# The last modulation row (gb): its sum over the rows of the slab moved from TensorE to VectorE, with one float32 matmul of ones a slab

**Profiler page.** How to read it: one execution, slowest core, us unless ns; L and a number is a source line. 1 busy time by engine, 2 the same in 40 slices (tenths; PEclk the granted TensorE clock), 3 DMA queues, 4 the chain that set the end, 5 groups by cost and what they waited for, 6 DMA issues and landing times.

```text
span 3164.7 us, 39297 instructions; the slowest of 8 cores (3140.3 to 3164.7 us)
## 1 busy us (share of the span) xinstructions
PE 2925.3 (92%) x15064; PEld 1387.7 (44%) x15064; DVE 935.4 (30%) x1873; ACT 608.5 (19%) x1158; POOL 158.7 (5%) x144
## 2 busy tenths in 40 slices
PE   1268799999989999999999998999999999999999
PEld 0134355554544444444444443444444444444444
DVE  3341687777766531111111101111111111101111
ACT  0012166766633331101000000000101010000000
POOL 1000200000000000000000000000000000000000
PEclk8589899999999999999999999999999999999999
DMA  9738445336734766548578369645544536634663
GB/s 176 145 93 94 54 59 77 54 55 90 128 104 146 159 109 66 41 33 75 54 68 74 35 111 104 87 76 67 44 37 35 45 28 53 49 32 63 90 83 78
DMA packets 259013, 242.81 MB, mean 77 GB/s; under 512 B 6032, under 2 KB 235536, under 8 KB 252432
## 3 DMA queue, kind: packets, MB, share of 16 engines
q0 software_dynamic: 227728, 146.91, 49.7%
q1 hardware_dynamic: 31104, 93.39, 9.2%
HBM read 500.42 MB, written 37.75 MB: 170 GB/s over the span
## 4 chain that ended last, share of the span: by engine, by line
PE 84%; DMA 8%; DVE 5%; issue 2%; ACT 1%; DVEq 0%; SPq 0%; ACTq 0%; POOLq 0%
PE PSf L750 21%; PE PSf L742 21%; PE PSf L787 20%; PE PSf L622 6%; PE PSf L613 5%; DMA xs<-x 4%; PE PSf L716 2%; PE PSf L701 2%; PE PSf L679 1%; DMA wb<-wmod 1%; DMA d<-dw 1%; PE PSf L597 1%; DVE bn L817 1%; PE PSf L567 1%; DMA sah<-wmod 1%
## 5 line engine op out<-in xcount | busy, mean ns | idle before, releaser
L742 PE MATMUL PSf<-h2b,gu 128*128 128x512 bf16 x3072 | 694.4, 379 | 0.0
L750 PE MATMUL PSf<-h2b,gu 128*128 128x512 bf16 x3072 | 694.4, 379 | 0.0
L787 PE MATMUL PSf<-d,fuse 128*128 128x512 fp8e4 x3072 | 665.7, 380 | 16.1 <-DMA d<-dw 13.8
L1047 DVE SCALAR_TENSOR_TENSOR fuse<-PSf,gsus,sy 128x512 bf16<-128x512 f32 x192 | 144.2, 751 | 1168.9 <-PE PSf L750 1167.1
L787 PEld LDWEIGHTS PSf<-d,fuse 128*128 128x128 bf16 x3072 | 300.9, 98 | 381.0 <-issue 20.5
L750 PEld LDWEIGHTS PSf<-h2b,gu 128*128 128x128 fp8e4 x3072 | 300.6, 98 | 362.4
L742 PEld LDWEIGHTS PSf<-h2b,gu 128*128 128x128 fp8e4 x3072 | 300.2, 98 | 360.6
L1198 ACT ACTIVATE sy<-PSf,gsus 128x512 bf16<-128x512 f32 x192 | 131.9, 687 | 1514.7 <-PE PSf L742 1514.7
L622 PE MATMUL PSf<-wos,at 128*128 128x512 bf16 x1024 | 231.6, 384 | 0.0
L1070 DVE TENSOR_TENSOR yt<-PSf,gb_b 128x512 f32<-128x512 f32 x64 | 44.3, 692 | 578.3 <-PE PSf L787 557.5
L1001 DVE TENSOR_REDUCE negmax<-PSf 128x1 f32<-128x640 f32 (+4 forms) x256 | 188.5, 736 | 60.2 <-PE PSf L689 58.1
(11 more groups left out here) (90 smaller groups left out, 1606.5 us busy)
## 6 DMA issues: line engine op xcount, KB each, us to landing
wb<-wmod POOLq DMA_DIRECT2D x12, 2048.0 KB, 20.7
gu<-gw POOLq DMA_DIRECT2D x24, 1024.0 KB, 18.2
gu<-uw POOLq DMA_DIRECT2D x24, 1024.0 KB, 28.9
d<-dw POOLq DMA_DIRECT2D x48, 512.0 KB, 9.7
xs<-x SPq DMA_DIRECT2D x16, 1024.0 KB, 9.7
x1c<-x SPq DMA_DIRECT2D x16, 1024.0 KB, 7.3
x1s<-x1c SPq DMA_DIRECT2D x16, 1024.0 KB, 4.9
yx<-x1s SPq DMA_DIRECT2D x64, 256.0 KB, 4.2
```

Source lines behind the costliest of these rows:

```text
L742: mm = e.matmul(bank(g % 2 * 2), gu8[:, p % 2, 0, kc, mi * 128:(mi + 1) * 128], h2b[tt][:, kc, :], start=(kc == 0), stop=(kc == 15))
L750: mm = e.matmul(bank(g % 2 * 2 + 1), gu8[:, p % 2, 1, kc, mi * 128:(mi + 1) * 128], h2b[tt][:, kc, :], start=(kc == 0), stop=(kc == 15))
L787: mm = e.matmul(bank(tc), fuse[:, m, tc * 128:(tc + 1) * 128], d8[g % 8][:, mi, :], start=(m == 0), stop=(m == NM - 1))
L1047: e.scalar_tensor_tensor(fuse[:, m, tt * 512:(tt + 1) * 512], bank(g % 2 * 2 + 1), gsus[:, 48 + m:49 + m], sy[:, g % 2, :], ALU.mult, ALU. ...
```

**Timings so far.**

| | us |
|---|---|
| median of 3 runs | 3165.82 |
| the three runs | 3159.64, 3165.82, 3418.23 |
| the profiled execution: its own time | 3166.25 |
| its span, slowest core (fastest core) | 3164.7 (3140.3) |
| PE busy | 2925.3 (92%) |
| DVE busy | 935.4 (30%) |
| ACT busy | 608.5 (19%) |
| chain that ended last: PE, DMA, DVE | 84%, 8%, 5% |

**Reference program.**

```python
mod = (_silu(L0_c) @ L0_wmod).reshape(L0_c.shape[0], 6, 1, -1)
sa, ca, ga, sb, cb, gb = (mod[:, 0], mod[:, 1], mod[:, 2], mod[:, 3], mod[:, 4], mod[:, 5])
ga = (2 * (ga >= 0) - 1) * jnp.maximum(jnp.abs(ga), 0.25)
gb = (2 * (gb >= 0) - 1) * jnp.maximum(jnp.abs(gb), 0.25)
h = _layernorm(x, axis=-1) * (1 + ca) + sa
x = x + ga * _L0_attn_ref(h, ...)      # local attention, 16 heads, 4 KV heads, window 512
h = _layernorm(x, axis=-1) * (1 + cb) + sb
x = x + gb * _L0_ffn_ref(h, ...)       # fp8 weights: down(silu(gate(h)) * up(h)), inner width 6144
return x
```

**Change tried.** VectorE now multiplies each of the 16 row blocks of a slab with its column of `silu(c)` (`csil`, one number a partition) and adds them up in the float32 tile `gacc`, four blocks behind each of four units (52 to 55, 62 to 65, ...). Behind the units 56, 66, 76 and 86 TensorE sums `gacc` over the partitions by one float32 matmul with a tile of ones, and what VectorE does to the row then follows there. The next `ws` slab is loaded when `gacc` of the one before is done. `gacc` and `ones` lie where `csib` lay, which isn't made a second time. The diff, without the declarations of the semaphores `one_ok` and `gb_ac`, which take the place of `c_rep2`:

```diff
-FF_MOD = {52: 0, 62: 1, 72: 2, 82: 3}
+FF_ACC = {52 + 10 * s + i: (s, i) for s in range(4) for i in range(4)}
+FF_MOD = {56: 0, 66: 1, 76: 2, 86: 3}
...
+    gacc = sb("gacc", [128, 512], F32, O_C)
+    ones = sb("ones", [128, 128], F32, O_C + 2048)
...
             if p in (8, 9, 10):
-                e.wait_ge(gb_mm, p - 7)
+                e.wait_ge(gb_ac, p - 7)
                 load_gb(p - 7)
...
                 if f == 0 and u in FF_MOD:
                     s = FF_MOD[u]
-                    e.wait_ge(d_ws, 16 * (s + 1))
                     e.wait_ge(l2_ev, 64)
-                    e.wait_ge(c_rep2, 1)
-                    for kc in range(16):
-                        mm = e.matmul(bank(4 + s), csib[:, kc, :], ws[:, kc, :],
-                                      start=(kc == 0), stop=(kc == 15))
-                    mm.then_inc(gb_mm, 1)
+                    e.wait_ge(one_ok, 1)
+                    e.wait_ge(gb_ac, s + 1)
+                    e.matmul(bank(4 + s), ones[:, :], gacc[:, :], start=True,
+                             stop=True).then_inc(gb_mm, 1)
...
-        replicate(csib, csil, c_rep2)
+        e.memset(ones[:, :], 1.0).then_inc(one_ok, 1)
...
+                if f == 0 and u in FF_ACC:
+                    s, i = FF_ACC[u]
+                    if i == 0:
+                        e.wait_ge(d_ws, 16 * (s + 1))
+                        if s > 0:
+                            e.wait_ge(gb_mm, s)
+                    for kc in range(4 * i, 4 * i + 4):
+                        settle()
+                        if kc == 0:
+                            mark(e.tensor_scalar(gacc[:, :], ws[:, 0, :],
+                                                 csil[:, 0:1], None, ALU.mult))
+                        elif kc < 15:
+                            mark(e.scalar_tensor_tensor(
+                                gacc[:, :], ws[:, kc, :], csil[:, kc:kc + 1],
+                                gacc[:, :], ALU.mult, ALU.add))
+                        else:
+                            e.scalar_tensor_tensor(
+                                gacc[:, :], ws[:, kc, :], csil[:, kc:kc + 1],
+                                gacc[:, :], ALU.mult, ALU.add).then_inc(gb_ac, 1)
```

More of the change, by code:

```diff
@@ L295, in build @@
     ga_ok = sem("ga_ok")
-    c_rep2 = sem("c_rep2")
+    one_ok = sem("one_ok")
+    gb_ac = sem("gb_ac")
     gg_mm = sem("gg_mm")
```

**Effect.** Change in run time: -0.46%.

| | before | after |
|---|---|---|
| median, us | 3165.64 | 3148.70 |
| lowest, us | 3159.64 | 3146.23 |
| ratio, 95% interval | | 0.9954 [0.9939, 0.9969] |
| profiled execution: its own time / its span, us | 3166.25 / 3164.7 | 3147.50 / 3146.0 |
| mean granted clock, core by core | 0.971 to 0.975 | 0.971 to 0.974 |

The kernel is faster by 0.46%, 14.5 us of 3163, with 10 to 19 us inside the interval.

A forecast was written before the change was run, and what follows sets the result against it. The prediction took TensorE to bound the first gate and up pass: 13.8 us of matmuls removed, 4 us added, net about 10 us, so 3163 less 10 gives 3153 us, range 3142 to 3164.

The forecast's parts named there:

- TensorE bounds the stage, so what leaves it leaves the end: First pass over gate and up: TensorE has no idle time, so time removed from it comes off the kernel's end.
- 13.8 us are removed, four float32 matmuls are added at about 1.0 us each, net 10 us: TensorE, first gate and up pass: four blocks of 16 bf16 matmuls go, float32 ones cost 4 us; net bounds 7 and 13.
- 64 VectorE operations fit into its idle gaps: VectorE ahead of its fuse operations: four new operations take 3.2 us of a 6.2 us gap, so they cost nothing.
- The third slab lands about 2 us after VectorE wants it: Slab loads, asked for later and up to 41 us to land: the third is about 2 us late, which is absorbed.
- The first five down slabs are asked for later, but in time: Down loads: asked for 28 us later than at 1726 us, with room before down begins at about 1816 us.
- A base of 3163 us less 10 gives 3153 us: Whole kernel: two of three earlier runs lie at 3160 and 3166 us; 3163 less 10 gives 3153 us.

**Why the prediction was right, and in what it was not.**

The main cause, outright: in the first gate and up stage TensorE has no idle time, and the change takes 10.4 us of matmuls out of it. The stage, from the first gate to the first down matmul, went from 681.7 to 671.3 us on all eight cores, and with the new float32 matmul made four times a slab, which puts 10.3 us back, it was 681.6 us again. Its 16 float32 matmuls of 0.86 us are the same 13.8 us as the 64 bf16 ones before, and that the stage came back within 0.1 us leaves next to nothing for what else changed, such as the second copy of `silu(c)` that VectorE no longer makes.

- *TensorE bounds the stage, so what leaves it leaves the end.* Right. With one bf16 matmul a slab left of 16, and VectorE doing nothing new, the stage shrank by 13.0 us for 60 matmuls.
- *13.8 us are removed, four float32 matmuls are added at about 1.0 us each, net 10 us.* (The 1.0 us was an estimate between 0.22 and 1.7 us.) Right in mechanism, slightly mis-sized in one term: a float32 matmul of 128x512 takes 0.86 us of TensorE, four times the 0.216 us of a bf16 one. 13.8 - 3.4 = 10.4 us. The Trainium skill (FP8 and Floating Point Precision, section TensorE Precision Notes) says that true FP32 takes four passes through the array. The trace agrees in the total, 0.86 against 0.216 us, though it shows them as two instructions of 0.43 us each.
- *64 VectorE operations fit into its idle gaps.* Right. Four of them take 3.3 us of a gap of 6.2 us (0.75 us each, 0.85 us from start to start, where the forecast took 0.69 and 0.8 us). With 60 of the 64 left out, the stage stayed at 671.3 us.
- *The third slab lands about 2 us after VectorE wants it.* Wrong, at no cost: it landed 22 us ahead of its use. The forecast took the 41 us to landing from loads that were issued right behind a pair of gate and up slabs. Asked for later, the third slab came 17 us behind such a pair, and the fourth with nothing else on the way. For these loads (issues by line: engine, count, size, us to landing) the kernel after shows, from 1590 to 1640 and from 1660 to 1700 us, the third and the fourth slab:

```profile
ws<-wmod POOLq DMA_DIRECT2D x1, 2048.0 KB, 23.3
gu<-gw POOLq DMA_DIRECT2D x1, 1024.0 KB, 18.2
...
```

```profile
ws<-wmod POOLq DMA_DIRECT2D x1, 2048.0 KB, 14.9
...
```

and in its timeline the third slab's issue and VectorE's first use of it:

```profile
1592.44 1.14 POOL L497 DMA_DIRECT2D ws<-wmod  x1 [15.79 <-DVE gacc L1071]
```

```profile
1637.59 0.48 DVE L1064 TENSOR_SCALAR gacc<-ws,csil 128x512 f32<-128x512 bf16 x1
```

It landed at 1592.4 + 23.3 = 1615.7 us, 22 us ahead of its use, and no wait for a slab stands in the waits of either engine in this stretch. The landing time is most of the miss but not all of it: the load was asked for 45 us ahead of its use, where the forecast comes to 39 us, so that even with 41 us to landing it would have been 4 us early.

- *The first five down slabs are asked for later, but in time.* Right. They were issued from 1735.8 to 1739.2 us and took at most 30.7 us, to 1770 us; down began at 1798.5 us, after a wait of 1.11 us for the last fuse, as before the change. The 28 us by which the forecast put them off were counted in units; from the first gate matmul the issue came 17 us later (608.6 us behind it against 591.4), as the stage had lost 10.4 us by then. The issue of these five loads in GpSimd's timeline of the kernel after:

```profile
1735.77 4.38 POOL L491 DMA_DIRECT2D d<-dw  x5 [46.75 <-PE PSf L772]
```

the time to landing of these five:

```profile
DMA to landing us min/median/max: 10.4/22.3/30.7
```

and its timeline where down begins:

```profile
1797.50 0.75 DVE L1051 SCALAR_TENSOR_TENSOR fuse<-PSf,gsus,sy 128x512 bf16<-128x512 f32 x1 [6.16 <-PE PSf L756]
...
1798.50 1.67 PE L791 MATMUL PSf<-d,fuse 128*128 128x512 fp8e4 x7 [1.11 <-DVE fuse L1051]
```

- *A base of 3163 us less 10 gives 3153 us.* Measured 3148.7 us, 14.5 us less. The base was the weak term: it was taken as a property of the kernel, but the part of the kernel ahead of the change differs from profile to profile of one kernel. In the first profile of the kernel before it was 1126.5 us in the mean of the cores, and in a second one of the same kernel 1119.3 us; after the change 1120.9 us. So the first two profiles differ by 5.6 us there, which the second profile of the kernel before shows is not the change's. The times of whole runs say the same: the kernel before, near 3163 us in the first comparison, had a median of 3155.4 us when the pair was timed once more, and the kernel after went only from 3148.7 to 3146.4 us. The ratio of that second comparison is 0.9966 [0.9948, 0.9984], 10.7 us. So the 4 us over 10.4 did not come back, and no stage that the change touches holds them; both intervals hold 10.4 us, and neither is narrow enough to leave out the other's ratio by itself. Whether the launch, the chip or something else made the first base longer stays open. The mechanism gave 10.4 us of the 14.5; that the whole lay inside the range of 3142 to 3164 us is owed to its width for the rest.

**What to carry to other kernels.**

Where one engine has no idle time and another waits for it at each step, work moved from the first to the second saved its whole time on the first, less what it left there, when it was put behind the step's own operation and stayed under the gap: here 13.8 us of matmuls went for 3.4 us, and four VectorE operations took 3.3 us of each gap of 6.2 us. What happens past the gap was not tried. Read such a change from the stage that it touches, core by core, which repeated within 0.1 us, and not from the whole kernel, whose head moved by 7.2 us between two profiles of the same kernel, against a gain of 10.4 us. Read a load's time to landing together with what was issued just ahead of it: a slab of 2 MB took about 41 us right behind another pair of loads, 23.3 us when issued 17 us behind one, and 14.9 us alone. No run changed this by itself, so it is a reading of the traces.

**What the runs showed of the hardware that was not expected.**

With VectorE's work cut from 16 operations a slab to one multiplication, the first of these came 0.2 us after GpSimd began to issue a load. The timeline of that kernel, core 7, with the second of them for comparison:

```profile
1514.44 1.15 POOL L478 DMA_DIRECT2D gu<-gw  x1 [52.96 <-PE PSf L756]
1514.67 1.14 DVE L1062 TENSOR_SCALAR gacc<-ws,csil 128x512 f32<-128x512 bf16 x1
...
1584.60 0.48 DVE L1062 TENSOR_SCALAR gacc<-ws,csil 128x512 f32<-128x512 bf16 x1
```

The first multiplication took 1.14 us, against 0.48 us for the other three of its kind, on all eight cores, and it ended 0.2 us after that issue did. In the kernel after, three multiply-and-add operations at the same place beside the same issue kept their usual time (2.45 us for the three, as elsewhere), core 5:

```profile
1518.23 1.15 POOL L478 DMA_DIRECT2D gu<-gw  x1 [52.96 <-PE PSf L756]
1518.46 2.45 DVE L1067 SCALAR_TENSOR_TENSOR gacc<-ws,csil,gacc 128x512 f32<-128x512 bf16 x3
```

The Trainium skill (SBUF — State Buffer, section SBUF: two separate sides) says that VectorE in a two-port mode and GpSimd lock a shared pair of ports, and that the later one waits for the whole instruction. The multiplication agrees with it in part: the later operation ended just behind the earlier one, but after a wait for the whole issue as recorded, to 1515.59 us, and 0.48 us of its own it would have ended at 1516.07 and not at 1515.81 us. Which port mode either operation had, no run here shows, so this cause is not shown. It cost nothing: the stage took 671.3 us here as in the kernel after, as VectorE has time to spare ahead of its next fuse operation.
